# A graph network on an 8192 x 8192 adjacency matrix: middle passes with blocks in groups of two, diagonal blocks beside a lone product

### What is the reference?

```python
def reference(x, adj, u, W, W0, b0, W1, b1, W2, b2):      # the four layers, inlined
    h = max(layernorm(x), 0); x = x + adj @ (h * (u >= 0.1) / 0.9)
    h = max(layernorm(x), 0); x = x + relu(concat([h, adj @ h / max(deg, 1)]) @ W.T)   # deg: row sums of adj
    h = max(layernorm(x), 0); x = x + (1 - 0.1 * h - 0.01 * sum(h * (adj @ h), axis=1))
    h = max(layernorm(x), 0)
    w = adj * adj
    for Wk, bk in ((W0, b0), (W1, b1), (W2, b2)):
        h = (w @ h) @ Wk.T + bk
    return x + h
```

### What was edited?

The second and third pass are ordered in groups of two blocks: the plain products of both, then two squares (that held from the group before, and that of the first block), so the sequence is paired, paired, lone, lone instead of paired, lone, paired, lone. A phase can now have a mate: a diagonal block's product, which goes tile by tile into the lower half of its own bank while all four tiles of a lone product go into the upper half of theirs. In the second pass the mate is a plain diagonal block beside a lone square, in the third a squared diagonal block beside a lone plain product. Banks opened by such a phase are cleared in both halves by small products with zeros. The order of the blocks, the buffers and the arithmetic of each product stay.

```diff
--- before.py
+++ after.py
@@ -57,6 +57,8 @@
 DIAGONAL_US = {2: 3.4, 3: 5.7, 4: 3.4}
 BANKS_OF_ROW = {2: (1, 1), 3: (2, 0), 4: (1, 0)}
 
+GROUP = 2
+
 
 class Visit:
@@ -71,11 +73,14 @@
 class Phase:
 
 
-    def __init__(self, n, visit, squared):
+    def __init__(self, n, visit, squared, mate=None):
+        self.mate, self.mate_squared = mate or (None, False)
+        self.parts = [(visit, squared)] + ([mate] if mate else [])
         self.n, self.visit, self.squared = n, visit, squared
         self.halves = (visit.s, squared) in HALVES
         self.unsplit = visit.whole or self.halves or visit.s in (2, 3) and not visit.paired
         self.joined = []
+        self.diagonal = self.unsplit and not visit.whole and not self.halves
         self.split_no = None
         self.opens = []
         self.steps = []
@@ -200,41 +205,61 @@
             return {2: [3], 3: [3, 4] if v.paired else [3], 4: [4, 5] if v.paired else [4], 5: [5]}[v.s]
         return {1: [0, 1] if v.paired else [0], 2: [1, 2] if v.paired else [1], 3: [JOINED]}[v.s]
 
-    def _add(self, v, squared):
-        ph = Phase(len(self.phases), v, squared)
-        v.phases.append(ph)
+    def _add(self, v, squared, mate=None):
+        ph = Phase(len(self.phases), v, squared, mate)
+        for visit, _ in ph.parts:
+            visit.phases.append(ph)
         self.phases.append(ph)
+
+    def _narrow(self, lones, diagonals):
+
+        for k, (v, squared) in enumerate(lones):
+            self._add(v, squared, diagonals[k] if k < len(diagonals) else None)
+        for v, squared in diagonals[len(lones):]:
+            self._add(v, squared)
 
     def _phases(self):
         self.phases = []
-        held = None
         for v in self.visits:
-            if held and v.s > 3:
-                self._add(held, True)
-                held = None
-            if v.plain:
+            if v.s == 1:
                 self._add(v, False)
-            if held:
-                self._add(held, True)
-                held = None
-            if v.square:
-                if v.s > 3:
-                    self._add(v, True)
+        for s in (2, 3):
+            visits = [v for v in self.visits if v.s == s]
+            held, diagonals = [], []
+            for k in range(0, len(visits), GROUP):
+                group = visits[k:k + GROUP]
+                plains = [(v, False) for v in group]
+                squares = held + [(v, True) for v in group[:-1] if v.square]
+                held = [(v, True) for v in group[-1:] if v.square]
+                if s == 2:
+                    for v, squared in plains:
+                        if v.paired:
+                            self._add(v, squared)
+                    self._narrow(squares, [part for part in plains if not part[0].paired])
                 else:
-                    held = v
-        if held:
-            self._add(held, True)
+                    self._narrow(plains, diagonals)
+                    diagonals = []
+                    for v, squared in squares:
+                        if v.paired or v.r == ORDER[s][0]:
+                            self._add(v, squared)
+                        else:
+                            diagonals.append((v, squared))
+            if s == 2:
+                self._narrow(held, [])
+            else:
+                self._narrow(sorted(held + diagonals, key=lambda part: not part[0].paired), [])
+        for v in self.visits:
+            if v.s > 3:
+                self._add(v, True)
         self.splits = []
         for ph in self.phases:
             if not ph.unsplit:
                 ph.split_no = len(self.splits)
                 self.splits.append(ph)
-        for ph in self.phases:
-            v = ph.visit
-            if v.ends_row and (v.s != 2 or not ph.squared):
-                self.row(v.s, v.r).final = ph.n
-            if ph.squared or v.ends_row:
-                self.row(v.s, v.r).final_square = ph.n
+        for v in self.visits:
+            w = self.row(v.s, v.r)
+            w.final = max(w.final or 0, v.phases[0 if v.s == 2 else -1].n)
+            w.final_square = max(w.final_square or 0, v.phases[-1].n)
 
     def _splits(self):
...
@@ -320,17 +347,18 @@
                         yield held.pop((done, name)), (done, name)
 
         for ph in self.phases:
-            v = ph.visit
-            w = self.row(v.s, v.r)
-            name = {1: "lone" if not v.paired else "pair", 2: "lone" if ph.squared else "pair",
-                    3: "pair" if ph.squared else "lone", 4: "pair", 5: "lone"}[v.s]
-            ph.bank_name = name
-            wanted = [name]
-            if v.s == 1 and v.r == 0 and v.ends_row:
-                wanted.append("pair")
-            if v.s == 2 and v.ends_row and w.i == 0:
-                wanted.append("lone")
-            for b in wanted:
+            wanted = []
+            for v, squared in ph.parts:
+                w = self.row(v.s, v.r)
+                name = {1: "lone" if not v.paired else "pair", 2: "lone" if squared else "pair",
+                        3: "pair" if squared else "lone", 4: "pair", 5: "lone"}[v.s]
+                wanted.append((w, name))
+                if v.s == 1 and v.r == 0 and v.ends_row:
+                    wanted.append((w, "pair"))
+                if v.s == 2 and w.r == ORDER[2][0]:
+                    wanted.append((w, "lone"))
+            ph.bank_name, ph.mate_bank = wanted[0][1], "pair"
+            for w, b in wanted:
                 if b not in w.bank:
                     if not free:
                         free += [x for q in self.phases[ph.n:ph.n + 2] for x in released(
...
@@ -579,7 +607,9 @@
                     pe.wait_ge(turned_read, u.turned_read[other])
 
             def clear(bank):
-                nc.tensor.matmul(bank, zeros[:, 0:P], zeros[:, :], start=True, stop=False, skip_group_check=True)
+                for half in range(2):
+                    nc.tensor.matmul(ps[half * D:(half + 1) * D, bank, :], zeros[:, 0:D], zeros[:, :], start=True,
+                                     stop=False, skip_group_check=True)
 
             def product(out, st, moving, start=False):
                 return nc.tensor.matmul(out, st, moving, start=start, stop=False, skip_group_check=True)
@@ -588,38 +618,46 @@
                 pe.wait_ge(total_ready, w.r)
                 return product(ps[D:2 * D, w.bank["lone"], :], ones[:, :], total[:, 0, :])
 
-            def plain_or_square(ph):
-                if ph.squared:
+            def plain_or_square(ph, v, square):
+                if square:
                     pe.wait_ge(squared, ph.square)
                 else:
-                    pe.wait_ge(adj_loaded[ph.visit.q % NA], adj_count(ph.visit))
+                    pe.wait_ge(adj_loaded[v.q % NA], adj_count(v))
 
             def half_block(ph, w):
+
+
+
 
                 v = ph.visit
                 slot, slot_whole = HALVES[v.s, ph.squared]
-                plain_or_square(ph)
+                plain_or_square(ph, v, ph.squared)
+                if ph.mate:
+                    plain_or_square(ph, ph.mate, ph.mate_squared)
+                opens = not ph.mate and any((row, name) == (w, ph.bank_name) for row, name, _ in ph.opens)
                 for k in range(TB):
-                    half = k % 2
+                    if ph.mate:
+                        own_product(ph.mate, plan.row(ph.mate.s, ph.mate.r).bank["pair"], k)
+                    half = 1 if ph.mate else k % 2
                     st = h_one[:, v.j * SPLIT + k, slot, :, 0] if k < SPLIT else h_whole[:, v.j, slot_whole, :, 0]
                     last = product(ps[half * D:(half + 1) * D, w.bank[ph.bank_name], :], st,
-                                   adj[:, v.q % NA, k, :], k < 2 and bool(ph.opens))
+                                   adj[:, v.q % NA, k, :], k < 2 and opens)
                 last.then_inc(mm, 1)
 
+            def own_product(v, bank, k):
+
+                if k == SPLIT:
+                    st = h_whole[:, v.j, OWN[v.s], :, 0]
+                elif v.s == 2:
+                    st = h_raw[:, v.j * SPLIT + k, 2, 1, :]
+                else:
+                    st = h_one[:, v.j * SPLIT + k, 0, :, 0]
+                return product(ps[0:D, bank, :], st, adj[:, v.q % NA, k, :])
+
             def diagonal_block(ph, w):
-
-                v = ph.visit
-                plain_or_square(ph)
-                if ph.opens:
-                    clear(ps[:, w.bank[ph.bank_name], :])
+                plain_or_square(ph, ph.visit, ph.squared)
                 for k in range(TB):
-                    if k == SPLIT:
-                        st = h_whole[:, v.j, OWN[v.s], :, 0]
-                    elif v.s == 2:
-                        st = h_raw[:, v.j * SPLIT + k, 2, 1, :]
-                    else:
-                        st = h_one[:, v.j * SPLIT + k, 0, :, 0]
-                    last = product(ps[0:D, w.bank[ph.bank_name], :], st, adj[:, v.q % NA, k, :])
```

(65 more changed lines are left out.)

### What does the profiler show before the change?

How to read it: one execution, slowest core, us unless ns; L and a number is a source line. 1 busy time by engine, 2 the same in 40 slices (tenths; PEclk the granted TensorE clock), 3 DMA queues, 4 the chain that set the end, 5 groups by cost and what they waited for, 6 DMA issues and landing times. The chain is left out here.

```text
span 3083.4 us, 29992 instructions
## 1 busy us (share of the span) xinstructions
PE 2987.4 (97%) x11137; PEld 1613.2 (52%) x11137; DVE 1728.5 (56%) x2685; ACT 1658.0 (54%) x1181; POOL 108.6 (4%) x183
## 2 busy tenths in 40 slices
PE   8999999999999999999999999999999999987887
PEld 4666665544445555555545555555546666642223
DVE  8767788897856545444444454555457777720000
ACT  2344433210036666666646554544447888877776
POOL 1000000000000000000000000000000000000000
PEclk9999999999999999999999999999999999999999
DMA  9899898888855565555555555555567889899997
GB/s 361 343 351 348 330 333 329 318 300 300 302 203 201 211 224 202 216 209 208 208 196 204 197 209 201 208 204 208 203 231 291 338 339 349 338 386 420 421 420 323
DMA packets 124063, 862.10 MB, mean 280 GB/s; under 512 B 15437, under 2 KB 15886, under 8 KB 21518
## 3 DMA queue, kind: packets, MB, share of 16 engines
q1 hardware_dynamic: 115200, 838.91, 72.7%
q0 software_dynamic: 6912, 18.88, 1.6%
q10 hardware_dynamic: 1806, 2.39, 0.2%
HBM read 851.74 MB, written 8.39 MB: 279 GB/s over the span
## 5 line engine op out<-in xcount | busy, mean ns | idle before, releaser
L809 ACT ACTIVATE adj<-adj 128x2048 f32<-128x2048 f32 x528 | 1001.7, 1909 | 531.0 <-PE ps L585 450.6
L957 DVE TENSOR_TENSOR lo<-adj,hi 128x1536 fp32r<-128x1536 f32 (+1 forms) x562 | 915.7, 1633 | 632.9 <-ACT hi L816 591.7
L585 PE MATMUL ps<-adj,h_whole 128*128 128x512 f32 (+1 forms) x2112 | 1089.9, 606 | 0.9 <-ACT adj L809 0.6
L585 PE MATMUL ps<-hi,h 128*128 128x512 f32 (+1 forms) x3108 | 1030.7, 464 | 2.7 <-ACT hi L816 2.6
L585 PE MATMUL ps<-adj,h_one 128*64 128x512 f32 x2448 | 805.7, 610 | 59.5 <-ACT adj L809 59.5
L816 ACT ACTIVATE hi<-adj 128x1536 fp32r<-128x1536 f32 (+1 forms) x428 | 577.4, 1349 | 398.0 <-PE ps L585 330.0
L585 PEld LDWEIGHTS ps<-hi,h 128*128 128x128 f32 (+1 forms) x3108 | 597.6, 193 | 354.2 <-issue 247.1
L585 PEld LDWEIGHTS ps<-adj,h_whole 128*128 128x128 f32 (+1 forms) x2112 | 338.8, 172 | 302.6 <-issue 283.0
L585 PEld LDWEIGHTS ps<-adj,h_one 128*64 128x64 f32 x2448 | 207.0, 138 | 492.4 <-issue 335.6
L585 PE MATMUL ps<-lo,h 128*128 128x512 f32 (+1 forms) x1554 | 456.7, 397 | 2.6 <-DVE lo L957 0.8
L585 PE MATMUL ps<-adj,h_raw 128*128 128x512 f32 (+1 forms) x780 | 362.6, 596 | 14.7 <-DVE h L901 14.7
(11 more groups left out here) (97 smaller groups left out, 897.4 us busy)
## 6 DMA issues: line engine op xcount, KB each, us to landing
adj<-adj_in SPq DMA_DIRECT2D x800, 1024.0 KB, 4.9
x_s<-xb POOLq DMA_DIRECT2D x48, 128.0 KB, 3.6
xb<-x_s POOLq DMA_DIRECT2D x48, 128.0 KB, 3.6
xb<-x_in POOLq DMA_DIRECT2D x32, 128.0 KB, 5.2
u<-u_in ACTq DMA_DIRECT2D x8, 256.0 KB, 7.1
out<-xb POOLq DMA_DIRECT2D x16, 128.0 KB, 5.4
wide<-wide_in ACTq DMA_DIRECT2D x1, 96.0 KB
w<-w_in ACTq DMA_DIRECT2D x1, 64.0 KB
```

Of the source, the lines that this page charges most:

```text
L585: return nc.tensor.matmul(out, st, moving, start=start, stop=False, skip_group_check=True)
L809: nc.scalar.activation(adj[:, slot, :, :], adj[:, slot, :, :], ACT.Square).then_inc(squared, 1)
L957: nc.vector.tensor_tensor(lo[:, z % NH, 0:ph.tiles, :], adj[:, slot, 0:ph.tiles, :], hi[:, z % NH, 0:ph.tiles, :].bitcast(F32), ALU.subtra ...
```

### How fast was the old version?

| what | before |
| --- | --- |
| time, median of 3 (lowest to highest) | 3084.67 us (3083.07 to 3085.06) |
| profiled execution: its own time, its span | 3085.31 us, 3083.4 us |
| PE busy (share of the span) | 2987.4 us (97%) |
| PEld (weight loads) busy | 1613.2 us (52%) |
| DVE busy | 1728.5 us (56%) |
| ACT busy | 1658.0 us (54%) |
| HBM read, over the span | 851.74 MB, 279 GB/s with the writes |
| granted TensorE clock, mean | 0.998 |

### Faster or slower?

Change in run time: -2.4%.

| what | before | after |
| --- | --- | --- |
| time, median of 4 (lowest to highest) | 3084.86 us (3083.07 to 3085.21) | 3011.68 us (3011.02 to 3012.68) |
| ratio, 95% interval | | 0.9764 (0.9747 to 0.9781) |
| span of the profiled execution | 3083.4 us | 3010.8 us |
| PE busy in the span | 2987.4 us | 2912.8 us |

The kernel became 73.2 us faster. The busy time of TensorE fell by 2987.4 - 2912.8 = 74.6 us, the span by 72.6: what left is busy time of TensorE, and its share stays at 97%.

What follows compares the result with a forecast made beforehand. TensorE was taken to set the time in both middle passes. 3084.7 us less 91 (43 from fewer changes of shape, 48 from diagonal partners) plus 15 for waits and clears gave 3009 us, range 2990 to 3040 in 8 of 10 cases.

Steps and rivals of the forecast that it cites:

- The price of a change of shape: Middle passes, TensorE: the two changes between lone and paired products cost about 0.36 us a period of 5.04 us.
- The number of changes saved: Middle passes, 240 paired blocks: in groups of two about 120 periods lose their changes, 120 x 0.36 = 43 us saved.
- The number of diagonal partners: Diagonal blocks beside a lone product: 28 find a partner, 1.72 us saved for each, 48 us together.
- The waits: New TensorE waits at the pass boundaries, and the clears of both halves: some 15 us allowed against the gain.
- The strongest way to a slower kernel: Row ends: each of 32 rows' chains some 3 us late at its first user, costing 96 us, about 3090 us; slower 0.05.

### Why was the prediction right, and which of its terms were off?

**The time.** The forecast was 3009 us, 2990 to 3040; it came to 3011.7 us. The main cause is what it named: TensorE is the limit in the second and third pass (300.00 of 300 us busy between 1200 and 1500 us, before and after), and the change takes time from it in two ways: fewer changes between products of 64 and of 128 columns, and diagonal products that run beside a lone one. The new order without diagonal partners measured 3052.6 us, 32.5 less than before, and diagonal partners without the new order 3038.2 us, 47.0 less; together they are worth 73.2 us. So each of the two gains by itself.

**The price of a change of shape** was put at 0.36 us for a pair of changes, from a period of 5.04 us less 2.96 for a paired and 1.72 for a lone block. Right: in the new order two paired and two lone blocks take 9.71 us instead of 10.08, which is 0.37 less. And it is the width that costs: in a kernel whose lone products fill all 128 columns a period took 6.39 us, just the 2.96 us of a paired block and four products of 0.86. The trace shows how. Between blocks of one width the next weights load right behind the load before; where the width changes, the load starts only about when the last product of the old width ends, 0.36 us after the load before on the way to 64 columns and 0.81 us on the way to 128. The Trainium skill, "TensorEngine Tiling (Array Packing)", Key Properties, says "Changing tiling mode (not just tile) drains the TensorE". These rows agree, and put the price at 0.36 us for going there and back.

**The number of changes saved** was sized at 120, half of 240. It was 99: the plan of before had 230 pairs of changes, not 240 (at ten diagonal blocks of the second pass two paired blocks stood together already), and that of after 131, not 120 (a group that holds a diagonal block has only one paired product). 99 x 0.36 = 36 us instead of 43.

**The number of diagonal partners** was put at 28 and was 24: 10 in the second pass, 14 in the third, since a diagonal block needs a lone product in the same or the next group. The price of 1.72 us each held on average: added to the new order, the partners took the kernel from 3052.6 to 3011.7 us, which is 41.0 us or 24 x 1.71, where the prediction had 48. It did not hold at every place, because the small products at the end of a row cost more or less with what stands beside them. With partners alone, a row of the second pass became 2.07 us shorter for its one diagonal block, and one of the third about 1.50. In the second, the transposes that end a row stood between two narrow products and took 0.7 us (10.89 us from one paired product to the next, where 10.18 do without them); with the partner they come right before a paired one, where the width changes anyway, and take 0.4 (8.84 against 8.47). Added to the new order, where the transposes stand elsewhere again, the partner was worth 1.36 us at four such places (10.54 to 9.18) and 1.71 at four others (8.82 to 7.11).

In the third pass the partner itself is worth the full price. From one paired product to the next, across two lone blocks and a diagonal one, before and with partners alone:

```profile
1809.06 1.96 PE L585 MATMUL ps<-hi,h 128*128 128x512 f32 x6
...
1819.24 1.96 PE L585 MATMUL ps<-hi,h 128*128 128x512 f32 x6
```

```profile
1772.87 1.96 PE L615 MATMUL ps<-hi,h 128*128 128x512 f32 x6
...
1781.34 1.98 PE L615 MATMUL ps<-hi,h 128*128 128x512 f32 x6
```

That is 10.18 us against 8.47, 1.71 less. The other 0.2 us goes at the row's end: its small products moved from before a lone block to behind one, and the period that holds them takes 7.36 us instead of 7.16. A lone product that followed a diagonal one had started beside it already in before:

```profile
1813.43 2.74 PE L585 MATMUL ps<-adj,h_one 128*64 128x512 f32 x6
1816.00 0.59 PE L585 MATMUL ps<-adj,h_whole 128*64 128x512 f32 x1
1816.01 0.65 PE L585 MATMUL ps<-adj,h_one 128*64 128x512 f32 x1
...
1816.92 0.59 PE L585 MATMUL ps<-adj,h_whole 128*64 128x512 f32 x1
...
1817.72 1.02 PE L585 MATMUL ps<-adj,h_one 128*64 128x512 f32 x2
1818.67 1.14 PE L585 MATMUL ps<-adj,h_whole 128*128 128x512 f32 x2
```

At 1816.01 the upper half is at the lone block while the lower half still has the last tile of the diagonal one. That gained nothing: the lower half had six products to run, four of the diagonal block and two of the lone one, and 6 x 0.86 = 5.16 of the 5.24 us to the next paired product are theirs.

**The waits** were allowed 15 us, at the pass boundaries and for clearing both halves. 36 + 41 = 77 us less the measured 73 leaves 4 net, and they came in another place. From 850 us, shortly before the second pass, to the first rows of the third (1590 us before, 1570 after) the waits of TensorE that the traces name did not grow (6.7 us before, 6.2 after); in the rest of the third pass they went from 0.2 to 2.2 us. There the paired product is a square, two come in a row, and at five places ScalarE's square came late and the stretch took 7.6 us instead of 6.75, together 4.3 us. Eleven row ends in that pass cost 0.2 us more, since their small products now stand between two paired blocks (5.30 - 2.96 = 2.34 us) and no longer between a paired and a lone one (7.17 - 5.04 = 2.13): 2.3 us. In the new kernel's favour there is the start of the second pass, of which 40 us went at a mean granted clock of 0.91 before and of 0.96 after; behind its third row end, with as many products done, the new kernel is 2.5 us ahead, with hardly any of the saved work behind it. In part that is the clock's doing and not the change's. 77 + 2.5 - 4.3 - 2.3 = 72.9 us. By passes the sum fits less well: the rest of the second pass saved 35 us where 33 are counted, the third 34 where 37 are, and these 2 to 3 us stay open. So the gain was sized 14 us too high and the allowance some 11 too high, and the two misses nearly cancelled; that 3009 lies so close is in part luck.

**The strongest way to a slower kernel**, that 32 chains at the ends of rows would each arrive 3 us late, did not come about. With groups alone, where the chains have the same length and the same order, the second pass saved what the changes of width predict: counted after as many products, it was 2.4 us ahead of before behind the third row end and 19.3 at the end of the pass, so 16.9 us, against 45 x 0.36 = 16.2. In the third pass it saved 10 us where 54 x 0.36 = 19 was to be had; the same five late squares (4.3 us) and paired products that followed each other 0.07 us later on average (54 of them, 3.7 us) are seen in its trace, and the rest, some 1 us, is left open.

### What carries over to other kernels?

On a matmul engine that is always busy, look at the sum of block times against the period: what is over is the price of their order. Here it was the change of column width, and batching blocks of one width took away some two fifths of it (99 of 230 pairs of changes) without any other work. Products that leave half of the columns idle can be paired with others like them, also from different matrices and into different banks, but what a pair is worth depends on what stood around it, so read it from two successive landmarks of the trace, with as many products behind both, and not from the products alone; and count such places in the schedule itself before multiplying.

### What did the runs show of the hardware that was not expected?

The two 64-column halves of TensorE do not wait for each other inside a run of narrow products: at 1816.01 us of the kernel before one half is already at the next block while the other still has a tile of the block before. Inside that lone block the fourth tile (`h_whole`), in the upper half, starts at 1816.92 us, ahead of the third (`h_one`), in the lower half, at 1817.72, although the program issues the third first. By itself this gained nothing there, since the other half still had all its products to run (5.24 us to the next paired product, 5.16 of them its six products of 0.86).

A stall of the same length at the same place led to different clocks. At the start of the second pass TensorE waited 2.14 us for a `hi` in the profile of before, and the granted clock of the 40 us around it was 0.91; with diagonal partners alone it waited 2.15 us at the same product, and the clock stayed at 1.00. With one profile of each, what decides it stays open. It bears on what is measured: the stretch behind the wait took 11.95 us at the first and 8.98 at the second, for the same products.
